# Masking half of the score banks on VectorE in tiles 0 to 11, and moving small work of the last token groups

### What does this kernel compute?

```python
# attention: x is layer-normed, q, k, v = x @ Wq.T, x @ Wk.T, x @ Wv.T; q and k get RoPE, then elu(.) + 1
def step(carry, qkv):
    K_sum, KV = carry
    q_t, k_t, v_t = qkv
    K_sum = K_sum + k_t
    KV = KV + k_t[..., :, None] * v_t[..., None, :]
    num = jnp.einsum('bhd,bhde->bhe', q_t, KV)
    den = jnp.maximum(jnp.einsum('bhd,bhd->bh', q_t, K_sum), EPS)
    return ((K_sum, KV), num / den[..., None])
# Y @ Wo.T + x, layer norm, rms norm, router, top 2 of 8
scores_topk, idx = jax.lax.top_k(scores, TOP_K)
weights = jax.nn.softmax(scores_topk, axis=-1)
# every token and each of its two experts
u, gate = jnp.split(up, 2, axis=-1)
h = u * jax.nn.silu(gate)
out = jnp.sum(down * weights[..., None], axis=-2) + skip
```

### Which lines change?

In tiles 0 to 11, banks 2 and 3 get no masking matmul; their first product starts the bank, and VectorE multiplies each of them by the 0/1 causal matrix on its way to SBUF, where ScalarE had applied Relu. One of these stands before `key_products` in VectorE's program and one behind it. Banks 0 and 1, and tiles 12 to 31, go as before. For the last three groups, the second weight and the gap are computed on VectorE behind the first weight, and not on GpSimd. SyncE issues six of the eight pad stores where it had four, ScalarE two. The address of the first pair is read before the waits on the pads and scatters, and the two weight loads of an expert share one semaphore, which ScalarE waits on before its first sum of squares.

```diff
--- before.py
+++ after.py
@@ -251,8 +251,7 @@
         rope_in = sem("rope_in")
         wo_in = sem("wo_in")
         misc_in = sem("misc_in")
-        up_in = [sem(f"up_in{e}") for e in range(experts)]
-        down_in = [sem(f"down_in{e}") for e in range(experts)]
+        weights_in = [sem(f"weights_in{e}") for e in range(experts)]
         x_loaded = [sem(f"x_loaded{u}") for u in range(XRING)]
         xT_loaded = [sem(f"xT_loaded{u}") for u in range(RING)]
         acc_stored = [sem(f"acc_stored{u}") for u in range(RING)]
@@ -296,6 +295,7 @@
         qT_ready = sem("qT_ready")
         scores_psum = sem("scores_psum")
         attn_cut = sem("attn_cut")
+        attn_masked = sem("attn_masked")
         num_psum = sem("num_psum")
         yT_ready = sem("yT_ready")
         state_psum = sem("state_psum")
@@ -387,6 +387,19 @@
 
             return group_end_at.get(n)
 
+        LAST_GROUPS = len(group_sizes) - 3
+
+        def weights_until(g):
+
+            return 2 * g + 2 * max(0, g - LAST_GROUPS)
+
+        def weights_done(eng, g):
+
+            if g < LAST_GROUPS:
+                eng.wait_ge(second_step, 2 * g + 2)
+            else:
+                eng.wait_ge(weight_step, weights_until(g + 1))
+
         def group_slots(g, ring=XRING, behind=0):
 
             first = (group_starts[g] + behind) % ring
@@ -408,6 +421,21 @@
         splits_at = [0]
         for k in range(tiles - 2 - FIRST_SPLIT):
             splits_at.append(splits_at[-1] + 2)
+        def masked_banks(n):
+
+            return [2, 3] if n < FIRST_SPLIT else []
+
+        def cut_banks(n):
+            return [g for g in range(4) if g not in masked_banks(n)]
+
+        def cuts_until(n):
+
+            return sum(len(cut_banks(m)) for m in range(n))
+
+        def masked_until(n):
+
+            return sum(len(masked_banks(m)) for m in range(n))
+
         late_pieces = list(range(splits_at[-1], up_pieces + down_pieces))
         assert len(late_pieces) == 12 and late_pieces[0] > up_pieces
 
@@ -455,7 +483,7 @@
 
             eng.nop(nofuse=True)
 
-        PADS_SP = 4
+        PADS_SP = 6
 
         def store_pads(eng, some):
 
@@ -514,6 +542,7 @@
             store_pads(sp, range(0, PADS_SP))
             step(tiles + 1)
             sp.wait_ge(table_ready, 1)
+            first_start = sp.value_load(start_u[0:1, 0:1], min_val=0, max_val=pad_region - 2 * P)
             sp.wait_ge(pads_stored, 16 * (experts + 1))
             for u in range(XRING):
                 sp.wait_ge(scattered[u], 32 * (tiles // XRING))
@@ -522,8 +551,11 @@
                 if not (isinstance(t, int) and t < 2):
 
                     sp.wait_ge(w_step, 6 * (t - 1))
-                start = sp.value_load(start_u[0:1, 2 * t:2 * t + 1] if isinstance(t, int) else start_u[0:1, bass.ds(2 * t, 1)],
-                                      min_val=0, max_val=pad_region - 2 * P)
+                if isinstance(t, int) and t == 0:
+                    start = first_start
+                else:
+                    at0 = slice(2 * t, 2 * t + 1) if isinstance(t, int) else bass.ds(2 * t, 1)
+                    start = sp.value_load(start_u[0:1, at0], min_val=0, max_val=pad_region - 2 * P)
                 sp.dma_start(xr[:, 2 * b:2 * b + 2, :],
                              routed_rows[bass.ds(start, 2 * P), :].rearrange("(i p) n -> p i n", p=P)).then_inc(pair_loaded[b], 16)
 
@@ -563,18 +595,18 @@
             def load_up(e):
                 at0 = 2 + e * KC * 2
                 act.dma_start(up_sb[:, at0:at0 + KC * 2, :],
-                              w_up[:, e, :].rearrange("p (j n) -> p j n", n=PIECE)).then_inc(up_in[e], 16)
+                              w_up[:, e, :].rearrange("p (j n) -> p j n", n=PIECE)).then_inc(weights_in[e], 16)
 
             def load_down(e):
                 at0 = 2 + e * 2
                 act.dma_start(down_sb[:, at0:at0 + 2, :],
-                              w_down[:, e, :].rearrange("p (j n) -> p j n", n=PIECE)).then_inc(down_in[e], 16)
+                              w_down[:, e, :].rearrange("p (j n) -> p j n", n=PIECE)).then_inc(weights_in[e], 16)
 
 
             unused = down_small[:, :, :].rearrange("p j n -> p (j n)").bitcast(BF16)
 
             def up_squares(e):
-                act.wait_ge(up_in[e], 16)
+                act.wait_ge(weights_in[e], 32)
                 if e > 0:
                     act.wait_ge(squares_ready, 2 * e)
                 nc.scalar.activation(unused[:, 0:KC * 2 * PIECE],
@@ -582,7 +614,6 @@
                                      ACT.Square, accum_out=squares[:, 0, e:e + 1]).then_inc(squares_ready, 1)
 
             def down_squares(e):
-                act.wait_ge(down_in[e], 16)
                 act.wait_ge(squares_ready, 2 * e + 1)
                 nc.scalar.activation(unused[:, 0:2 * PIECE],
                                      down_sb[:, 2 + e * 2:4 + e * 2, :].rearrange("p j n -> p (j n)"),
@@ -656,7 +687,7 @@
                 act.wait_ge(gap_step, 2 * g + 2)
                 if g >= 2:
 
-                    act.wait_ge(second_step, 2 * (g - 1))
+                    weights_done(act, g - 2)
                 nc.scalar.activation(egap[:, g % 2, 0:k], gap[:, g % 2, 0:k], ACT.Exp).then_inc(egap_ready, 1)
                 act.wait_ge(egap_ready, 2 * g + 1)
                 nc.scalar.activation(gap1[:, g % 2, 0:k], egap[:, g % 2, 0:k], ACT.Copy, bias=1.0).then_inc(egap_ready, 1)
@@ -724,7 +755,7 @@
                 if alive(n - 2) and last_steps:
                     residual_rows(n - 2)
                 if alive(n):
-                    for g in range(4):
+                    for g in cut_banks(n):
                         cut(n, g)
                 if alive(n + 2):
                     exponents(n + 2)
@@ -882,6 +913,13 @@
                                             ALU.mult, ALU.mult).then_inc(shift_ready, 1)
                 nc.vector.tensor_scalar(one_plus[:, b, :], inv3[:, at3, 1:2], 1.0, None, ALU.add).then_inc(shift_ready, 1)
 
+            def mask(n, g):
+                dve.wait_ge(scores_psum, 4 * n + g + 1)
+                if n >= 1:
+                    dve.wait_ge(num_psum, n)
+                nc.vector.tensor_tensor(attn[:, g, :, :], ps_scores[g][:, :].rearrange("p (h t) -> p h t", h=4),
+                                        causal.unsqueeze(1).to_broadcast([P, 4, P]), ALU.mult).then_inc(attn_masked, 1)
+
             half = HEAD_DIM // 2
 
             def rotate(n):
@@ -1008,10 +1046,17 @@
                 k, at0, s = group_sizes[g], g % 2, group_slots(g)
                 dve.wait_ge(egap_ready, 2 * g + 2)
                 if g >= 2:
-                    dve.wait_ge(second_step, 2 * (g - 1))
+                    weights_done(dve, g - 2)
                 nc.vector.reciprocal(w_first[:, at0, 0:k], gap1[:, at0, 0:k]).then_inc(weight_step, 1)
                 dve.wait_ge(xn_ready, group_starts[g] + k)
                 nc.vector.tensor_copy(rows[:, s, FIRST_EXPERT], top8_at[:, s, 0]).then_inc(weight_step, 1)
+                if g >= LAST_GROUPS:
+                    dve.wait_ge(weight_step, weights_until(g) + 2)
+                    nc.vector.tensor_tensor(rows[:, s, W_SECOND], w_first[:, at0, 0:k], egap[:, at0, 0:k],
+                                            ALU.mult).then_inc(weight_step, 1)
+                    dve.wait_ge(weight_step, weights_until(g) + 3)
+                    nc.vector.tensor_tensor(rows[:, s, W_GAP], w_first[:, at0, 0:k], rows[:, s, W_SECOND],
+                                            ALU.subtract).then_inc(weight_step, 1)
 
 
             def rank_products(g):
@@ -1242,8 +1287,14 @@
                     variances(n)
                 if n == tiles:
                     weights_of(ended2)
+                if alive(n):
+                    for g in masked_banks(n)[0:1]:
+                        mask(n, g)
                 if alive(n + 1):
                     key_products(n + 1)
+                if alive(n):
+                    for g in masked_banks(n)[1:]:
+                        mask(n, g)
                 if ended is not None and n < tiles:
                     one_hots(ended)
                 if alive(n + 1):
@@ -1452,7 +1503,7 @@
             def scatter(n):
                 g, u = group_of[n], n % XRING
                 pool.wait_ge(slots_ready, g + 1)
-                pool.wait_ge(second_step, 2 * g + 2)
+                weights_done(pool, g)
                 pool.wait_ge(xn_ready, n + 1)
                 pool.wait_ge(tok_ready, g + 1)
                 for k in range(2):
@@ -1491,7 +1542,7 @@
                     scale_q(n + 1)
                 if group_ended(n - 1) is not None and n < tiles:
                     member_total(group_ended(n - 1))
-                if ended2 is not None:
+                if ended2 is not None and ended2 < LAST_GROUPS:
                     second_weights(ended2)
                 if n - 2 in late_scatters:
                     scatter(n - 2)
@@ -1601,9 +1652,11 @@
 
                 if n >= 1:
```

(16 more changed lines are left out.)

### Where does the old version spend its time?

The page is one execution under the profiler, slowest core; times in us unless marked ns, Lnnn a source line. Parts: engine busy times, 40 slices in busy tenths (PEclk is TensorE's granted clock), DMA queues, the critical chain, the costliest instruction groups (busy, mean ns, idle before and its releaser), DMA issues. The chain is left out here.

```text
span 662.2 us, 17664 instructions
## 1 busy us (share of the span) xinstructions
PE 616.4 (93%) x5230; PEld 463.3 (70%) x5231; DVE 456.4 (69%) x1474; ACT 372.0 (56%) x777; POOL 338.3 (51%) x359
## 2 busy tenths in 40 slices
PE   5999999999999899998589999999999999999991
PEld 3666666666766566676349999999999999866660
DVE  4666767788889889888577666666666666555650
ACT  1688988688778678877655333333333333233430
POOL 2543666877777878776721333333333333333332
PEclk9999999999999999999979999999999999999997
DMA  7746532212222222111232443333333433343322
GB/s 226 287 160 239 169 127 82 81 56 68 81 82 59 96 81 70 46 50 50 81 122 56 74 66 64 66 62 64 62 66 62 66 64 63 54 65 53 56 31 24
DMA packets 42835, 56.80 MB, mean 86 GB/s; under 512 B 5488, under 2 KB 38128, under 8 KB 41744
## 3 DMA queue, kind: packets, MB, share of 16 engines
q0 software_dynamic: 13344, 17.97, 15.8%
q1 hardware_dynamic: 24880, 23.51, 12.5%
q10 hardware_dynamic: 4544, 14.48, 6.2%
HBM read 32.59 MB, written 23.35 MB: 84 GB/s over the span
## 5 line engine op out<-in xcount | busy, mean ns | idle before, releaser
L1508 POOL DMA_INDIRECT out<-attn,token_of x71 | 110.8, 1560 | 208.3 <-DVE attn L1307 155.6
L1837 PE MATMUL bank<-v_pad,up_sb 128*128 128x256 f16 x1344 | 155.6, 273 | 0.2 <-DVE v_pad L1316 0.2
L1837 PEld LDWEIGHTS bank<-v_pad,up_sb 128*128 x1344 | 131.4, 98 | 15.7 <-issue 0.7
L685 ACT ACTIVATE attn<-bank 128x512 f32<-128x512 f32 x128 | 66.1, 603 | 41.0 <-PE bank L1617 41.0
L1459 POOL DMA_INDIRECT routed_rows<-rows,slot_of x64 | 69.1, 1080 | 18.0 <-issue 14.6
L757 ACT ACTIVATE q_work<-bank,unscale 128x512 f32<-128x512 f32 x56 | 38.4, 686 | 69.4 <-PE bank L1837 69.3
L1803 PE MATMUL bank<-down_sb,phi 128*128 x448 | 75.1, 273 | 0.1
L1323 DVE SCALAR_TENSOR_TENSOR attn<-bank,hid_scale,q_work 128x512 f32<-128x512 f32 x56 | 42.1, 751 | 45.1 <-PE bank L1837 45.1
L1543 PE MATMUL bank<-wqk_sb,xT 128*128 128x512 f32 x128 | 63.3, 617 | 1.4 <-DVE rot_parts L900 1.4
L1803 PE MATMUL bank<-down_small,xT 128*128 x224 | 61.1, 273 | 0.0
L763 ACT ACTIVATE phi<-attn 128x512 f16<-128x512 f32 x56 | 35.1, 626 | 42.0 <-DVE attn L1323 42.0
(11 more groups left out here) (189 smaller groups left out, 1294.3 us busy)
## 6 DMA issues: line engine op xcount, KB each, us to landing
up_sb<-w_up ACTq DMA_DIRECT2D x8, 1024.0 KB, 5.2
rot_parts<-routed_rows SPq DMA_DIRECT2D x28, 260.0 KB, 3.2
xin<-x SPq DMA_DIRECT2D x32, 128.0 KB, 2.5
xT<-x_t SPq DMA_DIRECT2D x32, 128.0 KB, 3.0
down_sb<-w_down ACTq DMA_DIRECT2D x8, 512.0 KB, 6.7
out<-acc SPq DMA_DIRECT2D x32, 128.0 KB, 2.6
rot_parts<-routed_rows SPq DMA_DIRECT2D x15, 130.0 KB, 2.1
out<-attn,token_of POOLq DMA_INDIRECT x71, 3.9
```

The lines of the kernel that those rows point to most:

```text
L685: nc.scalar.activation(attn[:, g, :, :], ps_scores[g][:, :], ACT.Relu).then_inc(attn_cut, 1)
L1508: pool.indirect_dma_start(out=out[:, :], out_offset=bass.IndirectOffsetOnAxis(ap=token_of[:, w, :], axis=0), in_=y[:, u, :], in_offset=Non ...
L1837: last = nc.tensor.matmul(dst[:, q * 2 * P:(q + 1) * 2 * P], w[:, part * PIECE + n0:part * PIECE + n0 + P], rows_T[:, b, c, :], start=c == ...
```

### How long did it take before?

| what | value |
|---|---|
| time, median of 3 | 664.13 us |
| profiled execution, its own time | 664.04 us |
| its span | 662.2 us |
| PE (TensorE) busy | 616.4 us, 93% |
| DVE (VectorE) busy | 456.4 us, 69% |
| ACT (ScalarE) busy | 372.0 us, 56% |
| POOL (GpSimd) busy | 338.3 us, 51% |
| 80 to 120 us: PE, DVE, ACT, POOL busy of 40.00 | 37.69, 27.20, 33.99, 27.20 us |
| 120 to 160 us: PE, DVE, ACT, POOL busy of 40.00 | 40.00, 33.22, 29.79, 29.88 us |
| from one tile to the next, while weights load (key products of two tiles begin at 85.70 and 95.61 us) | 9.91 us |
| the same for two later tiles (124.68 and 133.86 us) | 9.18 us |
| 325 to 335 us, end of the first stage: PE busy of 10.00 | 2.02 us |

### Faster or slower?

Change in run time: -1.4%.

| | before | after |
|---|---|---|
| time, median of 4 runs | 663.92 us | 654.74 us |
| lowest and highest run | 662.26, 664.88 us | 653.67, 655.81 us |
| span of the profiled execution | 662.2 us | 652.9 us |

The ratio is 0.9864, with a 95% interval of 0.9839 to 0.9890: the kernel is 1.4% faster, by 9.2 us. The two spans differ by 9.3 us, and the two traces tell where all of it lies.

The account below looks back on a forecast made before the run. In the first stage ScalarE was taken to bound tiles while weights load, TensorE from tile 8. Gains of 4.9 + 1.8 + 1.5 = 8.2 us, less a little for crowded VectorE steps, gave 656.5 us, between 653.5 and 660.5 us.

Parts of the forecast that it names:

- VectorE's crowded steps: First stage, group ends: VectorE's extra work costs a little, taken off the 8.2 us sum without a stated size.
- the first term: Tiles 1 to 7: ScalarE's relief saves 7 x 0.7 = 4.9 us.
- the end of the stage: End of first stage: last scatter starts about 1.1 us sooner, address read ahead gives perhaps 0.4 us; 1.5 us in all.
- ScalarE sets the step while weights load: Tiles 1 to 7: ScalarE's loop loses 1.03 us a tile, about 0.7 remaining once it waits for TensorE again.
- Two masking matmuls are worth 0.52 us: First stage, each newly masked tile: TensorE loses two of four masking matmuls, half of 1.03 us, so 0.52 us.
- VectorE has room, and costs TensorE 0.15 us: Two masks of some 0.75 us fit VectorE's idle 1.33 and 1.41 us; the second costs TensorE some 0.15 us.
- Tiles 0 and 8 to 11 gain 1.8 us together: Five first-stage tiles each gain 0.52 less 0.15 us on TensorE: 5 x 0.37 = 1.8 us.
- The way to a slower kernel: VectorE late to its masks, value products wait 0.75 us longer, twelve tiles lose 0.3 us each: 667 us; slower: 0.05.

### Why was the prediction right?

The forecast was 656.5 us with a range of 653.5 to 660.5 us, a gain of 8.2 us less a little for VectorE's crowded steps. Measured were 654.74 us, where the kernel before took 663.92. A step here is the time from one tile's key products on VectorE, an operation of 0.42 us that comes once a tile, to the next tile's. Before, it was 9.91 us in most tiles while the weights load, and 9.17 us where TensorE sets the pace. The main cause of the gain is that **ScalarE set the pace while the weights loaded (the steps into tiles 3 to 8, and into tile 10) and was relieved of two of four cuts**. With VectorE cutting two banks, but TensorE's masking matmuls all put back, the stretch from tile 1 to tile 12 was still 4.82 us shorter, where the whole change made it 7.48 us shorter. With two banks left unmasked and all cuts on ScalarE it was 1.71 us shorter, and nothing of that came in tiles 3 to 8. The end of the first stage gave the remaining 1.8 us.

The range held, and the runs show the main mechanism. The gain came out 1.6 us larger than the 7.6 us forecast: the first term was 0.8 us too small, the end of the stage 0.3 us, and some 0.6 us had been taken off that were not lost.

- **ScalarE sets the step while weights load (right, a little small).** Seven steps times 0.7 us, 4.9 us, was forecast. The steps into tiles 2 to 8 gained 0.41, 0.90, 0.91, 0.90, 0.85, 0.91 and 0.86 us, 5.74 us in all (the first of them, 9.18 us before, was TensorE's). The forecast allowed for TensorE becoming the limit again; but TensorE had become shorter too. With only the cuts moved, the step was 9.20 us, TensorE's own; with the matmuls gone as well it was 9.01 us, and TensorE waited 0.18 us for ScalarE.
- **Two masking matmuls are worth 0.52 us (mis-sized: 0.43).** The forecast halved the 1.03 us that the trace shows for four. That duration reaches into what follows, as two lines of the kernel before show:

```profile
90.78 1.03 PE L1607 MATMUL bank<-cb 128*128 128x512 bf16 x4
...
91.64 1.05 PE L1543 MATMUL bank<-wo_sb,yT 128*128 128x264 f32 x4
```

  From the start of the masks to the start of the next products it was 0.86 us for four and is 0.43 us for two. With the matmuls alone left out, TensorE-bound tiles took 8.74 us where they had taken 9.17: 0.43.
- **VectorE has room, and costs TensorE 0.15 us (right on the whole, uneven).** A mask took 0.68 to 0.69 us, where 0.75 us was forecast. In a plain tile VectorE costs 0.02 us: 8.76 us, where the kernel without VectorE's masks took 8.74. In tiles 11 and 12 it costs 0.31 and 0.25 us by the same comparison (9.28 against 8.97, 9.00 against 8.75). No other crowded steps show a loss of this size, and their cost is part of what tiles 8 to 11 gave; the further 0.6 us that the forecast took off its sum for crowded steps is not found beside it. In the kernel that has all masking matmuls and VectorE's cuts too, the value products of one tile waited 0.22 us for the second mask.
- **Tiles 0 and 8 to 11 gain 1.8 us together (right in sum by luck, wrong in its parts).** The steps into tiles 9 to 12 gained 0.41, 1.03, 0.12 and 0.18 us, 1.74 us in all, and the first gained nothing (6.54 us from tile 0 to tile 1 in both kernels). The 1.03 us is not the masking matmuls' alone: on the way to tile 10 ScalarE makes the last two sums of squares, and TensorE waited 0.46 us for the evacuated attention output and 0.52 us for the queries. The lines of the kernel before, and the one of the kernel after:

```profile
110.61 1.02 PE L1607 MATMUL bank<-cb 128*128 128x512 bf16 x4 [0.46 <-ACT yT L615]
...
113.04 1.15 PE L1617 MATMUL bank<-q_work,kT 32*128 32x256 f32 x16 [0.52 <-ACT q_work L670]
```

```profile
105.84 1.15 PE L1670 MATMUL bank<-q_work,kT 32*128 32x256 f32 x16 [0.52 <-ACT q_work L701]
```

  Of the two waits the second is left. With only the cuts moved this step fell from 10.50 to 9.48 us, with only the matmuls left out it stayed at 10.45. That is ScalarE's relief once more, in a tile that the forecast gave to TensorE.
- **The end of the stage gives 1.5 us (it gave 1.8, by offsetting misses).** The forecast had the last scatter start about 1.1 us sooner, and took all of that as gain. It started 2.9 us sooner, 17.69 against 20.56 us behind the last key products, and only 0.93 us of it reached the experts: so much later came their first transposes with the second weights put back on GpSimd alone. The other 0.88 us is there in that run too. Its last scatter ended where it did before (22.02 and 21.99 us behind the last key products), its first load began 0.66 us earlier (23.76 against 24.42), and the load itself was 0.22 us shorter. From the landing of the last scatter to the issue of the load it was 0.86 us before and 0.27 us in that run, which is the address read ahead, for which 0.4 us was forecast. It was not tried alone, but nothing else that was altered stands in that stretch of SyncE's program. The other split of the pads gave nothing: with four on each engine the first load came 0.12 us earlier, not later, though in the kernel after its last wait, of 0.4 us, is for a pad store by the trace. What holds the transposes in the kernel after is neither scatters, pads nor rows but TensorE's 20 warm-up matmuls, 6.42 us long, by a narrow margin: the rows landed 0.1 us before these end.
- **The way to a slower kernel,** VectorE late by a whole mask in every tile, didn't happen: VectorE's idle 1.33 us before the key products took the first mask in full, and the key products began 0.08 us behind the end of TensorE's part (89.85 against 89.77 us), where it was 0.04 us before.

The two halves together (7.48 us from tile 1 to tile 12) are more than their sum (4.82 us with the cuts alone, 1.71 us with the matmuls alone). In tiles 3 to 8 the shorter TensorE work is worth nothing while ScalarE sets the step. Once it doesn't, the shorter work is worth 0.19 us a tile in four of the six (9.20 less 9.01) and 0.43 us in the step into tile 8 (9.48 less 9.05).

### What carries over to other kernels?

Ask tile by tile which engine's wait ends last: a page that said "TensorE 93% busy" hid seven steps in which ScalarE set the pace, and there two matmuls less bought nothing. The Trainium skill, "Perfetto Trace Analysis", section "Optimization Strategy", says that a kernel can have several regimes in which the most contended engine changes; these runs show two within the first stage, of 9.91 us a tile, set by ScalarE, and of 9.17 us, set by TensorE. To size matmuls that are taken away, take the time from their start to the start of the next products and not their shown duration (0.43 against 0.52 us here). A saving on one engine and one on another can be worth more together than apart (7.48 against 4.82 and 1.71 us here), so where two engines are nearly level, move work off both in one change.

### What did the runs show of the hardware?

- **The warm-up matmuls are slow, and not always equally.** TensorE runs 20 matmuls on a constant ahead of the experts. It had stood idle before them, and the granted clock had fallen to half. The windows of the kernel after, 321 to 327 us (busy us of PE, PEld, DVE, ACT and POOL with their instructions, granted clock, DMA share, GB/s):

```profile
321.00:324.00 3.00, 0.00 (x0) 0.00 (x0) 2.60 (x17) 1.04 (x4) 2.39 (x3) 0.50 0.52 175
324.00:327.00 3.00, 1.96 (x7) 1.40 (x8) 2.49 (x12) 2.21 (x3) 1.29 (x2) 0.50 0.86 294
```

  At 0.50, that is 1.2 GHz, weight loads of these matmuls start 0.43 us apart (326.17 and 326.60 us in the run with four pads on each engine). The Trainium skill, "TensorE: Matmul & The Clock Gate", section "Wait — 56ns, not 53.3ns?", has 426.7 ns from start to start for 512 columns while the array is cold; the trace agrees. The same 20 matmuls took 6.01 us in the run with the second weights back on GpSimd, 6.31 us in the run without VectorE's masks, 6.42 us in the kernel after and 7.05 us in the run with four pads on each engine. What differs is when the clock comes back: from 330 to 331 us the granted clock was 1.00 in the kernel after and 0.53 in the run with four pads on each engine, whose warm-up matmuls had begun 0.24 us earlier. Where they end last, this spread reaches the start of the experts.
- **Equal instructions, unequal stretches.** From the first expert matmul to the end of the span, with its instructions unchanged, it was 318.2 us before and after, and 316.2 to 318.5 us in the five other runs. This spread of 2.3 us is larger than all that the end of the first stage gave, while the steps of plain tiles repeat within 0.03 us. What makes it is not known. In the run with two banks unmasked (316.2 us) the data differ as well.
